# VectorE's steps of the first convolution: written out instead of a loop of two images

## What was changed

VectorE's 19 steps (-1 to 17) of the first convolution are all written out one behind the other; the counts waited for are constants then. The parameter `peeled` that `sweep` gets keeps its old behaviour at its default. The streams of TensorE, ScalarE, GpSimd and the queues keep their loops.

```diff
-STEPS_A, STEPS_C = 184, 60
+STEPS_C = 60
...
-def sweep(eng, n, step, line=None, count=0, per=2, first=-1, behind=2):
-    for t in range(first, per):
+def sweep(eng, n, step, line=None, count=0, per=2, first=-1, behind=2, peeled=1):
+    for t in range(first, per * peeled):
         step(Img(t // per, t % per, per))
     if line:
         line.enter(count)
-    with eng.Fori(1, n // per - 1) as q:
+    with eng.Fori(peeled, n // per - 1) as q:
         if line:
-            line.next_pass(q - 1)
+            line.next_pass(q - peeled)
...
     if line:
-        line.leave(n // per - 2)
+        line.leave(n // per - 1 - peeled)
     for t in range(n - per, n + behind):
         step(Img(t // per, t % per, per))
+
+
+def straight(eng, n, step, per=2, first=-1, behind=2):
+    for t in range(first, n + behind):
+        step(Img(t // per, t % per, per))
...
-            sweep(dve, IMAGES, a_step, L, STEPS_A)
+            straight(dve, IMAGES, a_step)
```

## What the kernel has to compute

```python
h = jax.nn.silu(pooled @ router_w1.T + router_b1)
probs = jax.nn.softmax((h @ router_w2.T + router_b2) / TEMPERATURE, axis=-1)
top_v, top_i = lax.top_k(probs, TOP_K)                 # 2 of 4 experts for each image
shared = silu(group_norm(einsum('oc,bchw->bohw', shared_w, x), ...))
y = lax.conv_general_dilated(x, we, (1, 1), 'SAME', ...)   # 3x3, chosen experts
moe_out = einsum('be,ebohw->bohw', gate, silu(group_norm(y, ge, be)))
x = x + shared + moe_out                               # x was layer-normalised over channels before
```

## Baseline

| | |
|---|---|
| median of 3 runs | 2024.89 us |
| lowest, highest | 2018.56, 2025.06 us |
| profiled execution, own time | 2020.43 us |
| profiled execution, span | 2018.7 us |
| mean granted TensorE clock | 0.939 |
| PE busy | 1681.6 us (83%) |
| DVE (VectorE) busy | 1492.9 us (74%), 5236 instructions |
| ACT (ScalarE) busy | 1015.3 us (50%) |
| POOL (GpSimd) busy | 1051.0 us (52%) |
| chain that ended last, by engine | PE 53%, DVE 21%, ACT 9%, issue 9% |

### Profiler output for the unedited kernel

How to read it: one execution, slowest core, us unless ns; L and a number is a source line. 1 busy time by engine, 2 the same in 40 slices (tenths; PEclk the granted TensorE clock), 3 DMA queues, 4 the chain that set the end, 5 groups by cost and what they waited for, 6 DMA issues and landing times.

```text
span 2018.7 us, 40348 instructions
## 1 busy us (share of the span) xinstructions
PE 1681.6 (83%) x9187; PEld 938.8 (47%) x9188; DVE 1492.9 (74%) x5236; ACT 1015.3 (50%) x1725; POOL 1051.0 (52%) x1198
## 2 busy tenths in 40 slices
PE   2678888888888829999999995589898959999958
PEld 2334444444444415555555552355555534444448
DVE  5767777776777757777777774877777657888857
ACT  1433443434444336777777773245656535555524
POOL 1002535544543556777777776335666445666620
PEclk7789999999999969999999997789999979999979
DMA  9500111111110124222222221312221023222146
GB/s 275 170 11 26 40 43 45 42 43 39 42 42 30 37 75 122 78 82 78 81 77 82 77 69 47 105 38 79 73 75 38 22 64 100 82 77 80 35 114 220
DMA packets 180064, 149.06 MB, mean 74 GB/s; under 512 B 19303, under 2 KB 161823, under 8 KB 179961
## 3 DMA queue, kind: packets, MB, share of 16 engines
q1 hardware_dynamic: 153336, 98.05, 17.6%
q0 software_dynamic: 26624, 49.93, 7.3%
HBM read 76.00 MB, written 77.34 MB: 76 GB/s over the span
## 4 chain that ended last, share of the span: by engine, by line
PE 53%; DVE 21%; ACT 9%; issue 9%; DMA 3%; POOL 2%; ACTq 1%; SPq 1%; DVEq 0%; POOLq 0%
PE banks L769 12%; PE banks L771 12%; PE banks L770 11%; PE banks L764 9%; PE banks L982 5%; ACT work L1099 5%; ACT work L1196 2%; PE banks L992 2%; DVE small L1483 1%; DVE small L1487 1%; PE banks L781 1%; DVE small L1512 1%; DVE small L1500 1%; POOL slot_rows L634 1%; ACT work L1129 1%
## 5 line engine op out<-in xcount | busy, mean ns | idle before, releaser
L655 POOL DMA_INDIRECT ffn_rows<-work x448 | 485.9, 1085 | 236.7 <-issue 167.6
L634 POOL DMA_INDIRECT slot_rows<-work,small x384 | 385.0, 1003 | 317.6 <-DVE small L1675 142.4
L764 PE MATMUL banks<-small,work 128*128 128x128 f32 x1216 | 176.7, 282 | 139.4 <-ACT work L1099 110.9
L1894 DVE TENSOR_TENSOR work<-work 128x512 f16<-128x512 f32 x376 | 261.3, 695 | 12.5
L769 PE MATMUL banks<-work,wa_h 128*128 128x512 f16 x576 | 227.4, 395 | 41.6 <-ACT work L1129 41.5
L769 PE MATMUL banks<-work,wb_h 128*128 128x512 f16 x648 | 247.2, 381 | 9.4 <-DVE work L1931 4.7
L770 PE MATMUL banks<-work,wb_h 128*128 128x512 f16 x648 | 246.9, 381 | 0.0
L771 PE MATMUL banks<-work,wb_l 128*128 128x512 f16 x648 | 246.9, 381 | 0.0
L764 PEld LDWEIGHTS banks<-small,work 128*128 128x128 f32 x1216 | 142.8, 144 | 205.0 <-issue 103.2
L1910 DVE SCALAR_TENSOR_TENSOR work<-banks,small,work 128x512 f32<-128x512 f32 x216 | 161.7, 749 | 102.1 <-ACT work L1210 102.1
L770 PE MATMUL banks<-work,wa_h 128*128 128x512 f16 x576 | 226.6, 393 | 0.0
(11 more groups left out here) (336 smaller groups left out, 3171.2 us busy)
## 6 DMA issues: line engine op xcount, KB each, us to landing
wa_l<-slot_rows SPq DMA_DIRECT2D x112, 264.0 KB, 2.9
work<-ffn_rows SPq DMA_DIRECT2D x32, 512.0 KB, 5.3
work<-in_x SPq DMA_DIRECT2D x16, 512.0 KB, 3.3
ffn_rows<-small SPq DMA_DIRECT2D x32, 256.0 KB, 3.8
out_image<-work SPq DMA_DIRECT2D x16, 512.0 KB, 3.1
ffn_rows<-work POOLq DMA_INDIRECT x448, 2.2
slot_rows<-work,small POOLq DMA_INDIRECT x384, 2.3
slot_rows<-small SPq DMA_DIRECT2D x17, 264.0 KB, 4.3
```

Of the source, the lines that this page charges most:

```text
L634: pool_e.indirect_dma_start(slots, bass.IndirectOffsetOnAxis(ap=slot_i[:, row_buffer(p, i, k), tt:tt + 1], axis=0), rows[row_buffer(p, i, ...
L655: pool_e.indirect_dma_start(dst, bass.IndirectOffsetOnAxis(ap=idg[old.v][:, qq, 0:1].bitcast(I32), axis=0), yt[old.u][:, qq, :], None, bou ...
L764: last = pe.transpose(dst[:, tt * P:(tt + 1) * P], x, ident)
L1894: dve.tensor_tensor(gl[i.u][:, j, :], g32[j], gh[i.u][:, j, :], ALU.subtract).then_inc(sem(p + "gl_done"), 1)
```

## On the chip

The edit hardly moved the run time (-0.37%).

The changed kernel takes 2018.1 us (median of 13 runs, 2009.63 to 2024.88), the kernel before 2024.78 us beside it (13 runs, 2018.56 to 2030.37). The ratio is 0.9963 with a 95% interval of 0.9947 to 0.9979: 7.5 us less (0.0037 x 2024.8; the medians differ by 6.7 us), clear of noise, and smaller than the 13 us that were forecast.

A forecast was written before the change was run, and what follows sets the result against it. The prediction took the first convolution's chain through VectorE, ScalarE and TensorE as the bound, so late VectorE delays everything. Jumps 6.5 us plus vanishing clock dips made 13 us off 2024.9 us: 2012 us, range 2003 to 2021 us.

The forecast's parts named there:

- the 13 us that were forecast: First convolution: likeliest gain from removing VectorE's five jumps, 13 us off the median of 2024.9 us.
- 6.5 us for the jumps: VectorE's loop, first convolution: removing the five jumps back gives 1.3 us each, 6.5 us.
- 6.5 us for dips of the clock that would vanish with them: First convolution: clock dips follow the jumps; if they go too, 1.3 us more for each of five.
- the case that the dips have another cause: First convolution: clock dips not due to the jumps, so about 2018 us remains; no separate chance given.
- the jump's standstill as exposed: VectorE at a jump back: stands 2.82 us before its next group statistics, delaying the chain behind it.
- The price of the loop: VectorE's loop, first convolution: 1.3 us a jump, from stretches of 39.00 and 37.70 us at clock 1.00.
- the direct part: VectorE after a jump: about 0.7 us net lost directly, as GpSimd's operation runs during the standstill.
- The way to a slower time: VectorE's straight-line code: fetching stands 2.8 us in each image, adding some 18 us, 2043 us; chance of slower 0.05.
- the jumps of the other engines were hidden: Other engines' loops, first convolution: their jumps stay and were taken as hidden; no size given.

## Review

### Why the prediction was right in direction and range, and too large in size

**The main cause.** With VectorE's steps of the first convolution written out, the kernel takes 2018.1 instead of 2024.8 us, since the five jumps back of VectorE's loop are gone, and with them what else the loop cost. Before, VectorE stood still for 2.8 us at each jump, 14.0 us in all, at a place where TensorE and ScalarE soon wait for it. At full TensorE clock an image with such a jump took 39.1 us and one without 37.6 us, and written out every image takes 37.0 to 37.5 us: some 2 us for each of five pairs of images, 10 us. Part of it did not arrive, and TensorE's clock fell along with the change, in the mean over the program from 0.936 to 0.934.

**The result came close by two errors that offset each other.** The forecast of 13 us was 6.5 us for the jumps and 6.5 us for dips of the clock that would vanish with them. The first was too small (some 10 us by the images at full clock), the second had the wrong sign (3 to 4 us were lost). The measured 2018.1 us is the very time that the forecast gave for the case that the dips have another cause; that is luck in the number, since the jumps and the loop were worth more than its 6.5 us.

**The standstill was on the path.** The forecast took the jump's standstill as exposed, because the next group statistics came behind it. With the jump moved to where VectorE waits 2.5 us in any case, the kernel keeps its loop and took 2014.8 us, ratio 0.9957. A pair of images fell from 76.7 to 75.5 us by that, written out it takes 74.7 us. So most of the loss hangs on the place of the jump. The Trainium skill (Runtime: NRT & Kernel Launch, Instruction fetch mechanics) says that a taken branch to a target outside the fetched pages stops execution until they come; the 2.8 us between the jump and the next operation agree with it, and the jump instruction itself takes 0.05 us in the trace. That it was the fetch was not tried by itself.

**The price of the loop was undersized.** The forecast had 1.3 us for each jump, 6.5 us in all, taking the difference of one stretch with a jump (39.00 us) to one in the first pass of the loop (37.70 us). That is near what the jump costs within the loop, 1.2 to 1.5 us. It left out what the loop costs besides, since both of its stretches lie in the loop: in it an image without a jump took 0.15 to 0.6 us more than written out, 0.8 us for a pair. At clocks of 0.937 and over the kernel with the moved jump took 2014.3 us and the written-out one 2011.3 us, which agrees. That these 3 us are the counts in registers is likely and not shown. Of the jump's own price the forecast called 0.7 us the direct part, and padding of 2.8 us in VectorE in place of the jump cost just that, 0.7 us an image. The reason is that GpSimd's 128x1024 addition of 2.35 us, which else stretches a VectorE operation from 0.2 to 2.3 us, runs during the delay. That it is GpSimd's was shown by moving the addition: the operation took 0.22 us. The Trainium skill (SBUF — State Buffer, SBUF: two separate sides) tells of a port pair that an operation of VectorE with two SBUF inputs and one of GpSimd that reads SBUF can only hold in turn; the trace agrees, 2.30 us against 0.22 us. What makes a real jump 0.5 to 0.8 us dearer than a delay of the same length stays open.

**The dips of the clock did not follow the jumps.** This step failed. The forecast counted 1.3 us for each of five dips and let them vanish with the jumps. They grew instead. In the profiled execution before, five images at 0.96 and 0.91 were 1.4 to 2.3 us longer than their like at full clock, some 9 us in all; after the change it was seven images, four of 40.2 to 40.7 us at 0.92 and three at 0.96, some 15 us in all (both sums are estimates from the images' times; in a second execution of the changed kernel it was some 12 us). Over all the runs it is seen when they are sorted by clock. Of 40 runs of the kernel before, 18 had a mean clock of 0.933 to 0.936 and took 2026.2 us on average; of 25 runs of the changed kernel 9 had such a clock and took 2015.5 us. At 0.937 and over it was 2021.7 us (19 runs) against 2011.3 us (5 runs). Another 32 runs of the kernel before have 2026.4 and 2022.1 us there. So at an equal clock the change is worth 10.4 to 10.7 us, near the 10 us from the stretches. Within each kernel 0.001 of mean clock goes with 1.3 to 1.6 us, and the means were 0.9360 and 0.9336: 3 to 4 us, which makes 7 us of the 10.5 us. That comparison sorts by a measured value and is no experiment: that the clock took the missing 3 us is argued, not shown. The kernel with all four engines written out speaks for it: its images at full clock take the same 37.0 to 37.8 us, its clock was 0.939 to 0.940 in five runs, and it took 2007.8 us. The kernel with two jumps left speaks against it as the whole account: at an equal clock it was 2 us faster than the kernel before, where 6 us would be due.

**Less work for TensorE lowered the clock.** With a third of the convolution's matmuls left out the clock fell to 0.89 in the mean, and the kernel took 2054.7 us with the loop and 2047.2 us written out. The Trainium skill (TensorE: Matmul & The Clock Gate, Part 1) has the same rule, that the gate lowers the clock when it finds TensorE idle, and adds that its windows run freely of the program, so that one kernel differs from run to run. The trace agrees with the first in these two kernels, and with the second so far as runs of one kernel ranged from 0.929 to 0.939. In the changed kernel the clock falls to one half (0.50) for 7.0 to 7.5 us or for 3.5 to 4.0 us, and each time where TensorE has just waited. The long falls begin at the router's logits: TensorE waits 1.4 us for ScalarE, does eight transposes and then sixteen matmuls of 8 columns, which take 1.85 us at full clock and up to 2.87 us in a dip. The short ones begin behind the wait of 2.40 us at the start of a step. Sixteen additional matmuls in that wait shortened it from 2.6 to 0.8 us, and in the written-out kernels no fall began there any more; but those at the logits stayed, and the time got no better. So the waits are where the clock falls, while most images with the same waits keep it: what decides is not shown.

**Straight-line code was no burden.** The way to a slower time, 2.8 us of fetching in each image, did not happen: the standstills of 2.8 us are gone and images take 37.0 to 37.5 us. That the jumps of the other engines were hidden was right as well: with those written out too, an image at full clock is no shorter.

**Open.** Why a dip strikes one image and not the next is not settled. Nor is why two jumps in place of five gave no gain (2026.5 us, ratio 1.0014, mean clock 0.933); the clock explains a part of it at most. Nor why the kernel with all engines written out held its clock better, which it did again with the added matmuls (2014.8 against 2020.7 us). Nor why the part behind the first convolution, the same in all kernels, took anything from 1353.3 to 1363.0 us. Work to put into the logits' stretch itself, where the falls remained, was not tried.

### What to carry to other kernels

A loop's jump costs what of its standstill no wait covers: before writing a loop out, look where its end falls in the step; with four jumps moved into a wait of 2.5 us the kernel gained as much as written out (2014.8 us), though its images stayed 0.2 to 0.6 us longer. A saving on the chain seems to bring its full size only if TensorE's clock holds, so compare the granted clock of both kernels along with the time, and compute a term for it only from a cause that has been shown, not from dips that merely follow something. Written-out streams of all engines were worth trying at once: 2007.8 us, ratio 0.9924, against 0.9963 for VectorE's alone.

### What the hardware showed that was not expected

- Less work made it slower: 36 of 108 matmuls an image fewer, and the time rose by 30 us, as the mean clock went from 0.936 to 0.89.
- Delaying VectorE by 2.8 us in five images left the total as it was (2014.5 us), at a mean clock of 0.937 instead of 0.934.
- Five images in succession went through a dip, each of 40.5 to 41.3 us, in a kernel whose images else take 37.4 us.
- Taking away a 2.3 us hold-up of VectorE in each image (the moved addition) shortened an image at full clock by 0.4 us only and took back the whole gain, 2031.0 us at a mean clock of 0.928 against 2017.3 us at 0.933.
- The clock falls by half for 3.5 to 4.0 us or for 7.0 to 7.5 us at a time, so an image at a mean of 0.92 runs at full clock but for some 7 us.
